# The two 16-head attention stages: output projection per 128 tokens in float32, key spread shared by two engines, epsilon inside the logarithm

## What was changed

- The projection weights stay in float32 (no split), and the transposed weighed values of a tile go to one float32 buffer (OS, two in turn) by one ScalarE copy; the low part on VectorE is gone.
- Each tile of 128 tokens is projected by 4 float32 products two steps after it, at the end of a step; the block of products after a chunk's last step is gone. The residual is formed per tile, in two pieces of 128x128, three steps after it; GpSimd adds a whole chunk to x from one of two buffers.
- The spread of the keys is divided: ScalarE writes two of the four masked copies with two scaled copies, then VectorE the other two.
- In layer 1 the scaling by 1/16 and the epsilon go into ScalarE's logarithm (scale and bias), and VectorE's instruction for them is gone; the Newton step after it is adjusted.
- The order of some of the norm's pieces within a step, and of the loop over chunks (two pairs in the loop, four chunks written out), differ.

```diff
+                        step_c(nc.vector.memset(spare[:, 1:2], 1e-6))
...
-            WO = st.WO = [res.take(f"WO{tag}_{i}", [P, DH, D], F32R) for i in range(2)]
-            WOf = place(f"WO{tag}_f", [P, DH, D], res.off - DH * D * 4)
+            WO = st.WO = res.take(f"WO{tag}", [P, DH, D])
...
-            groups = [[(w[k * P:(k + 1) * P, :], WQK[0][:, k], WQK[1][:, k], WQKf[:, k]) for k in range(DH)]
-                      + [(io[f"l{l}_wo"].rearrange("(k p) n -> p k n", p=P), WO[0][:], WO[1][:], WOf[:])]]
+            groups = [[(w[k * P:(k + 1) * P, :], WQK[0][:, k], WQK[1][:, k], WQKf[:, k]) for k in range(DH)]]
...
+                sp.dma_start(WO[:], io[f"l{l}_wo"].rearrange("(k p) n -> p k n", p=P)).then_inc(d_in.h, 16)
...
-                OH = work.take("OH" + tag, [P, DH, CH], F32R)
-                OL = work.take("OL" + tag, [P, DH, CH], F32R)
+                OS = [work.take(f"OS{tag}{i}", [P, DH, P]) for i in range(2)]
+                RTs = [RT, work.take("RT" + tag, [P, DH, CH])]
                 QKB, VBK, TR, O = BK[0], BK[1], (BK[2], BK[3]), O2[:, 0, 0:PAIRS * 2 * (DH1 + 1)]
+                PJ = O2[:, 1, 0:DH * P].rearrange("p (m t) -> p m t", m=DH)
...
                 def act_root(act, tt):
                     if l == 1:
-                        act.wait_ge(ss_eps.h, ss_eps.at(tt + 1))
-                        nc.scalar.activation(SS[:, 1], SS[:, 0], ACT.Ln).then_inc(ss_ln.h, 1)
+                        act.wait_ge(ss_sum.h, ss_sum.at(tt + 1))
+                        nc.scalar.activation(SS[:, 1], SS[:, 0], ACT.Ln, bias=spare[:, 1:2], scale=1.0 / DH1).then_inc(ss_ln.h, 1)
...
                         nc.vector.tensor_reduce(SS[:, 0], SQ[:], AXX, ALU.add).then_inc(ss_sum.h, 1)
-                        dve.wait_ge(ss_sum.h, ss_sum.at(tt + 1))
-                        nc.vector.tensor_scalar(SS[:, 0], SS[:, 0], 1.0 / DH1, 1e-6, ALU.mult, ALU.add).then_inc(ss_eps.h, 1)
...
-                def steps(step, end):
+                def steps(eng, step):
 
                     def body(c, p, more):
                         for t in range(1, TL):
                             step(c, t, p, more)
                         step(c + 1, 0, 1 - p, more, tail=True)
-                        end(c, more)
-                    return body
+
+                    body(0, 0, 2)
+                    with eng.Fori(0, NCH // 2 - 2) as j:
+                        body(2 * j + 1, 1, 2)
+                        body(2 * j + 2, 0, 2)
+                    body(NCH - 3, 1, 2)
+                    body(NCH - 2, 0, 1)
+                    body(NCH - 1, 1, 0)
...
-                        def out_t(pe, tt, t, back):
+                        def out_t(pe, tt):
 
                             pe.wait_ge(o_sb.h, o_sb.at(tt + 1))
-                            if back == 2:
-                                pe.wait_ge(pt_sb.h, pt_sb.at(2 * tt + 4))
+                            if isinstance(tt, int) and tt == NT - 1:
+                                pe.wait_ge(ot_hi.h, ot_hi.at(tt))
                             else:
-                                pe.wait_ge(ot_lo.h, ot_lo.at(tt))
+                                pe.wait_ge(pt_sb.h, pt_sb.at(2 * min(tt + 2, NT) if isinstance(tt, int) else 2 * tt + 4))
                             for g in range(DH):
                                 last = nc.tensor.transpose(TR_TO[:, g * P:(g + 1) * P], OT[:, 8 * g:8 * g + 8].rearrange("p h d -> p (h d)"), ident[:])
                             last.then_inc(ot_ps.h, 1)
 
-                        def project(m, half):
-
-                            cols = slice(half * CH // 2, (half + 1) * CH // 2)
-                            for k in range(DH):
-                                last = split3(O2[:, m, cols], WO[0][:, k, m * P:(m + 1) * P], WO[1][:, k, m * P:(m + 1) * P],
-                                              OH[:, k, cols], OL[:, k, cols], k == 0, k == DH - 1)
-                            return last
-
-                        def project_rest(c, more):
-                            pe.wait_ge(o_sb.h, o_sb.at(TL * (c + 1)))
-                            project(0, 0)
-                            pe.wait_ge(ot_hi.h, ot_hi.at(TL * (c + 1)))
-                            pe.wait_ge(ot_lo.h, ot_lo.at(TL * (c + 1)))
-                            for m in (1, 0):
-                                project(m, 1).then_inc(out_ready.h, 1)
+                        def project(tt, t):
+
+                            pe.wait_ge(ot_hi.h, ot_hi.at(tt + 1))
+                            pe.wait_ge(out_taken.h, out_taken.at(2 * tt))
+                            for m in range(DH):
+                                for k in range(DH):
+                                    last = nc.tensor.matmul(PJ[:, m], WO[:, k, m * P:(m + 1) * P], OS[t % 2][:, k], start=(k == 0), stop=(k == DH - 1))
+                            last.then_inc(out_ready.h, 1)
...
+                            f, cc = early(fr, nf, c, more)
+                            if t == 1:
+                                pe.wait_ge(out_taken.h, out_taken.at(2 * (tt - 2)))
+                                f.pe_mean(pe, cc)
                             if t == 3:
-                                f, cc = early(fr, nf, c, more)
+                                pe.wait_ge(out_taken.h, out_taken.at(2 * (tt - 2)))
                                 f.pe_var(pe, cc)
                             prev = (t - 1) % TL
                             if not first:
                                 weights_t(pe, tt - 1, prev, more or not tail)
                             if ahead(t, more, tail, 1):
                                 qk_t(pe, tt + 1, (t + 1) % TL)
-                            if t != 1 and not first:
-                                out_t(pe, tt - 2, (t - 2) % TL, 2)
+                            if past(tt, 2):
+                                out_t(pe, tt - 2)
                             if ahead(t, more, tail, 2):
                                 pe_v(pe, tt + 2, (t + 2) % TL, c + (t + 2) // TL, (p + (t + 2) // TL) % 2, False)
                             if not first:
-                                if t == 1:
-                                    pe.wait_ge(out_taken.h, out_taken.at(2 * c))
                                 weigh(pe, tt - 1, prev)
-                            if t == 1:
-                                f, cc = early(fr, nf, c, more)
-                                f.pe_mean(pe, cc)
-                            if tail:
-
-                                pe.wait_ge(ot_hi.h, ot_hi.at(tt - 2)); pe.wait_ge(ot_lo.h, ot_lo.at(tt - 2))
-                                f, cc = early(fr, nf, c - 1, more)
-                                pe.wait_ge(f_v.h, f.at(f_v, cc + 1))
-                                project(1, 0)
-                                out_t(pe, tt - 1, prev, 1)
+                            if past(tt, 2):
+                                if t == 1 and f.centred:
+                                    pe.wait_ge(f_d.h, f.at(f_d, cc + 1))
+                                if t == 3:
+                                    pe.wait_ge(f_v.h, f.at(f_v, cc + 1))
+                                project(tt - 2, t)
...
-                        def oh(tt, t, c):
+                        def oh(tt, t):
 
                             act.wait_ge(ot_ps.h, ot_ps.at(tt + 1))
-                            if t == 0:
-                                act.wait_ge(out_ready.h, out_ready.at(2 * c))
-                            nc.scalar.activation(OH[:, :, t * P:(t + 1) * P], TR_TO[:, 0:2 * P].rearrange("p (g q) -> p g q", g=2),
-                                                 ACT.Copy).then_inc(ot_hi.h, 1)
+                            act.wait_ge(out_ready.h, out_ready.at(tt - 1))
+                            nc.scalar.activation(OS[t % 2][:], TR_TO[:, 0:2 * P].rearrange("p (g q) -> p g q", g=2), ACT.Copy).then_inc(ot_hi.h, 1)
 
                         def q_t(tt, t):
                             act.wait_ge(t4_ps.h, t4_ps.at(tt + 1))
                             act.wait_ge(s_ready.h, s_ready.at(tt - 1))
                             nc.scalar.activation(QT[t % 2][:], TR_T4[:, 0:2 * P].rearrange("p (g q) -> p g q", g=2), ACT.Copy).then_inc(q_sb.h, 1)
+                            src = TR_T4[:, 2 * P:4 * P].rearrange("p (gb k) -> p gb k", k=T)
+                            kb = KB[t % 2][:].rearrange("p g b h k -> p (g b) h k")
+                            nc.scalar.activation(kb[:, :, 2], src, ACT.Copy, scale=hmask4[:, 2:3])
+                            nc.scalar.activation(kb[:, :, 3], src, ACT.Copy, scale=hmask4[:, 3:4]).then_inc(ka_sb.h, 1)
...
                         def spread_k(tt, t):
 
-                            dve.wait_ge(q_sb.h, q_sb.at(tt + 1))
+                            dve.wait_ge(ka_sb.h, ka_sb.at(tt + 1))
                             dve.wait_ge(s_ready.h, s_ready.at(tt - 1))
                             src = TR_T4[:, 2 * P:4 * P].rearrange("p (gb k) -> p gb k", k=T)
```

(103 more changed lines are left out.)

## The program it belongs to

```python
h = modulate(rmsnorm(x, norm1_w), sh_msa, sc_msa)
qkv = (h @ qkv_w.T).reshape(B, N, 3, H, D)
q, k, v = (qkv[:, :, 0], qkv[:, :, 1], qkv[:, :, 2])
q = rmsnorm(q, q_norm_w)          # v = mean(q*q); w * q * rsqrt(v + 1e-6), per head
k = rmsnorm(k, k_norm_w)
q_r, k_r = apply_rope3d(q[..., :ROPE_DIM], k[..., :ROPE_DIM], positions)
...
attn = jax.nn.softmax(jnp.einsum('bnhd,bmhd->bhnm', q, k) * scale, axis=-1)
o = jnp.einsum('bhnm,bmhd->bnhd', attn, v).reshape(B, N, C)
o = o @ proj_w.T + proj_b
x = x + g_msa * o
```

## Baseline

| what | us |
|---|---|
| median of 3 runs | 2256.51 (2255.77 to 2259.2) |
| the profiled execution, its own time | 2252.96 |
| its span in the profile | 2251.1 |
| TensorE busy over the span | 1965.9 (87%) |
| VectorE busy | 1442.6 (64%) |
| ScalarE busy | 972.8 (43%) |
| GpSimd busy | 818.7 (36%) |

### Profiler output for the unedited kernel

One profiled execution on the slowest core, in us unless ns is written; L12 is line 12 of the kernel. 1 busy time (PEld: TensorE's weight loads), 2 busy tenths in 40 slices (PEclk: granted clock), 3 DMA queues, 4 the chain that ended last, 5 costly groups with the idle time before them and its releaser, 6 DMA issues. The chain is left out here.

```text
span 2251.1 us, 40733 instructions
## 1 busy us (share of the span) xinstructions
PE 1965.9 (87%) x15142; PEld 1524.2 (68%) x15142; DVE 1442.6 (64%) x2121; ACT 972.8 (43%) x1599; POOL 818.7 (36%) x755
## 2 busy tenths in 40 slices
PE   5999999999988997677777799978898889998997
PEld 3788787887866775466555677756666667776674
DVE  3565665566664554688988566768888745553454
ACT  2444443443435665344545333324434456662222
POOL 2210211121023335566667333456666723440000
PEclk7999999999999999799999999998999989999998
DMA  4100000000010000100000000010000000003222
GB/s 172 67 2 1 2 1 2 1 1 1 2 38 24 0 0 1 43 2 0 0 0 1 25 0 0 0 38 2 1 0 0 2 29 0 0 0 102 84 66 75
DMA packets 25840, 44.30 MB, mean 20 GB/s; under 512 B 3952, under 2 KB 11952, under 8 KB 25584
## 3 DMA queue, kind: packets, MB, share of 16 engines
q1 hardware_dynamic: 25712, 42.48, 5.7%
HBM read 36.18 MB, written 6.29 MB: 19 GB/s over the span
## 5 line engine op out<-in xcount | busy, mean ns | idle before, releaser
L1168 DVE TENSOR_TENSOR Glb<-Gfb,Ghb 128x512 fp32r<-128x512 f32 x176 | 164.3, 942 | 103.7 <-ACT Ghb L1119 102.1
L321 POOL TENSOR_TENSOR Tm<-Dv,MOD 128x512 f32<-128x512 f32 x96 | 110.6, 1172 | 259.3 <-DVE Dv L378 167.7
L439 PE MATMUL bank<-HH,W1b 128*128 128x512 f32 x448 | 185.8, 415 | 14.1 <-PEq L1440 7.8
L459 POOL TENSOR_TENSOR spare<-RT 128x1 f32<-128x1 f32 x48 | 9.6, 200 | 491.1 <-DVE RT L450 491.1
L439 PE MATMUL O<-Ghb,W2b 128*128 128x512 f32 x352 | 144.3, 410 | 48.3 <-DVE Glb L1168 46.6
L440 PE MATMUL bank<-HL,W1b 128*128 128x512 f32 x448 | 178.9, 399 | 0.0
L441 PE MATMUL bank<-HH,W1b 128*128 128x512 f32 x448 | 178.5, 398 | 0.0
L310 POOL TENSOR_TENSOR XS<-Tm 128x512 f32<-128x512 f32 x48 | 70.6, 1472 | 236.6 <-ACT Tm L276 236.6
L441 PE MATMUL O<-Ghb,W2b 128*128 128x512 f32 x352 | 138.7, 394 | 0.0
L440 PE MATMUL O<-Glb,W2b 128*128 128x512 f32 x352 | 138.3, 393 | 0.0
L439 PEld LDWEIGHTS O<-Ghb,W2b 128*128 128x128 f32 x352 | 66.4, 188 | 82.6 <-DVE Glb L1168 64.8
(11 more groups left out here) (259 smaller groups left out, 5447.0 us busy)
## 6 DMA issues: line engine op xcount, KB each, us to landing
w<-l_w_dram SPq DMA_DIRECT2D x33, 256.0 KB, 3.6
wm<-w_mods_dram SPq DMA_DIRECT2D x6, 768.0 KB, 5.9
X<-xT_dram SPq DMA_DIRECT2D x16, 256.0 KB, 6.7
out_dram<-XO SPq DMA_DIRECT2D x8, 512.0 KB, 2.7
W2b_f<-l_w_dram SPq DMA_DIRECT2D x11, 256.0 KB, 5.1
WQK_f<-l_wqk_dram SPq DMA_DIRECT2D x8, 256.0 KB, 8.8
W1b_0f<-l_w_dram SPq DMA_DIRECT2D x8, 256.0 KB, 3.4
WV<-l_wv_dram SPq DMA_DIRECT2D x1, 1024.0 KB, 10.6
```

Source lines behind the costliest of these rows:

```text
L321: nc.gpsimd.tensor_tensor(Tm[:, k].rearrange("p (b t) -> p b t", t=T), Dv[:, k].rearrange("p (b t) -> p b t", t=T), m, ALU.mult).then_inc( ...
L439: nc.tensor.matmul(out, w_lo_ap, x_hi, start=first, stop=False)
L1168: nc.vector.tensor_tensor(Gl[m % gb][:], gf, Gh[m % gb][:].bitcast(F32), ALU.subtract).then_inc(g_lo.h, 1)
```

## Forecast, written ahead of the run

It took VectorE to bound layer 1's attention and TensorE's round layer 2's. 48 us from layer 1 and 24 us from layer 2 made 72 us off 2256.51: 2184 us, range 2152 to 2218 us.

## On the chip

Faster: a run takes 2.4% less time than it did.

| | us |
|---|---|
| before, median of 4 runs | 2256.86 (2255.77 to 2259.2) |
| after, median of 4 runs | 2204.2 (2202.17 to 2209.87) |
| ratio, 95% interval | 0.9764 (0.9742 to 0.9786) |
| the profiled execution's span after | 2200.9 (2251.1 before) |

What follows compares the result with a forecast made beforehand.

Steps and rivals of the forecast that it cites:

- Layer 2, forecast 24 us: Layer 2's attention: the 7.92 us block at each chunk's end goes, float32 products add 1.0 us a step; 24 us counted.
- the 31 us that the forecast had worked out: Layer 2: 3.9 us a chunk left after the added products, 31 us in 8 chunks, before VectorE catches up.
- Layer 1, forecast 48 us: Layer 1's attention: VectorE sets the pace and loses about 1.5 us a step, 48 us over 32 steps.
- should just fit: Layer 1: TensorE's added projection products fit, so nearly all of VectorE's 48 us is on the path.
- The way to a slower end: Both layers: serial spread and 1.4 us products cost 138 us against about 98 removed; 2296 us; slower by over 0.2%: 0.05.
- forecast to fit in ScalarE's gaps: Key spread: ScalarE's two more copies fit, as it is busy 111 of 280 us, and 147 of 300 in layer 1.

## Afterwards

### Why the prediction was right on the whole and wrong on layer 1

The measured 2204.2 us lie in the range given (2152 to 2218 us), 20 us above the point of 2184 us. Layer 1 gave 30 us less than forecast; that the total still lies in the range owes something to luck, as some 10 us of the measured gain of 52.7 us lie outside the two stages as traced or in the scatter between runs, and no term stood for them.

**Main cause.** The gain comes from two parts of the change that pay far more together than alone: the projection taken from a block at each chunk's end into the steps, and the epsilon taken off the way to ScalarE's logarithm. The projection alone gained 21 us (ratio 0.9903), the epsilon alone on the kernel before 4 to 5 us (0.9983, not clear of nothing), and both without the divided spread 48 us of 2259.48 us (0.9783); the whole change measures 0.9764. In the traces it is layer 1 where they need each other: there the projection alone cost 9.5 us, the epsilon alone gained 1.8, and both without the divided spread gained 18.3. In layer 2, which has no epsilon, the projection alone gained 18.4 us. What within the projection's part made it (the block gone, the low part gone, the residual per tile, the order of steps) was not tried one by one.

**Layer 2, forecast 24 us: right in size, in part by luck.** The forecast took the block at a chunk's end away, 7.92 us, and added 1.0 us of float32 products to each step. From the first to the last row maximum the stage lost 24.4 us, and the products took 0.91 us a step. Step by step it came out otherwise: the block's step lost 5.7 us (12.7 to 7.0) where 6.9 were forecast, the next two steps became 1.5 and 0.8 us longer where 1.0 each was forecast, and the step with the norm stayed at 9.8 us. The 7.92 us were not all products: for 2.87 of them TensorE was idle, waiting for VectorE's division of the chunk's last values.

```profile
1592.57 0.44 PE L1497 MATMUL bank<-ident,OTa 128*128 128x128 f32 x2 [2.87 <-DVE OTa L1677]
```

And of the 31 us that the forecast had worked out it took 7 off for the norm without a row for them. With the projection alone this layer lost 18.4 us; the rest may be the divided spread, counted there as nothing (with the spread put back on VectorE the layer took 8.0 us more), but layer 2 of kernels in which nothing of it was touched differed by 3.3 and 5.4 us, and the times of the whole kernel do not settle it. TensorE's mean granted clock in this layer's window went from 0.93 to 0.98; what that gave was not separated.

**Layer 1, forecast 48 us, measured 18.1 us: the step that failed.** It read from VectorE's busy share of 89% that VectorE sets the pace, and put what it loses, 1.5 us a step or 48 us, "nearly all of it on the path". The runs showed instead:

- The loss itself was mis-sized. From the first to the last row maximum VectorE's busy time fell by 28.3 us. Epsilon, low part and spread took 48.5 us off, but the residual in small pieces added 7.7 us (0.25 us a step, 0.17 estimated) and the three Newton instructions behind the row maximum 10.7 us, which no term had: one of them, 0.18 us at its shortest, took 1.05 us at a chunk's end and ended with GpSimd's addition to x.
- With the spread put back on VectorE, 0.53 us more a step, layer 1 took 304.9 instead of 305.2 us. A busy share of 89% was no limit.
- With the epsilon put back, layer 1 took 334.8 us, 29.6 us more, although the instruction was forecast at 21 us. With the same instruction added behind the logarithm, 6.9 us more. The place counted: it set what waits for the instruction and how long GpSimd holds it (811 against 332 ns on average).
- The forecast that TensorE's added products "should just fit" failed too. With the projection alone layer 1 took 332.7 us, 9.5 us longer than before: its short step went from 7.4 to 8.6 us. In the change it is 7.9 us.

What sets the pace of a short step is a round that goes through three engines. The timeline of all engines in the changed kernel's layer 1:

```profile
1016.98 0.69 DVE L1379 TENSOR_REDUCE SSa<-SQa 128x32 f32<-128x512 f32 x1 [1.26 <-ACT SQa L1348]
...
1017.70 0.32 ACT L1353 ACTIVATE SSa<-SSa,spare 128x32 f32<-128x32 f32 x1 [0.75 <-DVE SSa L1379]
1018.05 0.23 ACT L1355 ACTIVATE SSa<-SSa 128x32 f32<-128x32 f32 x1
1018.21 1.09 ACT L1600 ACTIVATE PTa<-bank 128x512 f32<-128x512 f32 x2
...
1018.86 0.66 PE L1467 MATMUL bank<-ident,QNa 128*128 128x128 f32 x4 [0.50 <-ACT PTa L1600]
...
1021.64 1.16 PE L1515 MATMUL O<-OSa,WOa 128*128 128x128 f32 x8
1022.56 0.70 PE L1326 MATMUL bank<-WQKa,HH 128*128 128x512 f32 x2
...
1024.23 0.60 ACT L1348 ACTIVATE SQa<-bank 128x512 f32<-128x512 f32 x1 [1.14 <-PE bank L1326]
1024.86 0.69 DVE L1379 TENSOR_REDUCE SSa<-SQa 128x32 f32<-128x512 f32 x1 [1.20 <-ACT SQa L1348]
```

Read it in a circle: sum, logarithm, exponential, copies of the weights, TensorE's transposes and, in its queue, values, weighing, projection and the next query and key product, then the squares and the next sum, 7.88 us later. Every idle time shown in it is ended by the stage just ahead. The products (0.92 us) lie on this round, and so does the epsilon where it stands ahead of the logarithm; the spread does not. With half of the products left out this short step went from 7.9 to 7.4 us, with the epsilon put back to 8.6, and with the spread put back it stayed at 7.9. The low part, which is not on the round as read here, was not tried alone.

The epsilon cost more than its length because GpSimd held it: with the epsilon put back it took 2.05 us instead of 0.18 us, ending with GpSimd's addition to x, in the step after a chunk's end. In the kernel before the same addition started 1.26 us ahead of the epsilon, which took 1.15 us and ended 0.04 us after it. In the kernel with the projection alone and in the one with the epsilon back, that step took 12.3 us; in the change, where the hold falls on an instruction behind the row maximum, 9.5 us. The Trainium skill, in "SBUF — State Buffer", section "Who interferes with whom", says that `tensor_scalar`, the epsilon's operation, can run in a mode that uses a port pair shared with GpSimd, and that the one that issues first then has the pair for its whole instruction while the other is blocked; the trace agrees, with the addition started 0.32 us ahead of the epsilon and the two ending at 1059.65 and 1059.68 us.

Gains in the short steps are not all kept: with half of the products left out a short step was 0.5 us shorter, the step with the norm 0.6 us longer, and layer 1 the same (304.6 us); TensorE's variance product then waited 1.85 instead of 1.10 us for the low part that GpSimd forms in the norm. The epsilon alone on the kernel before met the same wait, 2.42 instead of 2.12 us, and behind it a lower granted clock, 0.86 over the norm's step instead of 1.00. That is part of why it gained only 1.8 us in layer 1; what it would have gained at the full clock no run shows.

**The way to a slower end** (a spread in series and products at 1.4 us a step, 2296 us) did not come: the products took 0.91 us, and VectorE waited 15.0 us in 64 steps for ScalarE's copies, 0.23 us a step. The two copies were forecast to fit in ScalarE's gaps; to that extent they were waited for.

**Left open.** How the epsilon's 29.6 us divide between the hold and the lower clock after TensorE's idle time was not separated by a run. In the chunk read here the step with the hold was 2.9 us longer, and the step behind it, at a granted clock of 0.58 instead of 0.83, 3.6 us longer. Nor was the change tried without TensorE's wait for the residual of layer 1 in the step with the hold (2.42 us): no mean is formed there, and as the kernel reads the projection waits for the same count later in the step.

### What to carry to other kernels

A busy share, even of 89%, does not say that each microsecond taken from that engine comes back: follow the round of waits through all engines and ask of each removed instruction whether it stands on it, and what stands behind it in the next queue. Two parts of a change can be worth little alone and much together, so undo them one by one and also try them alone. An instruction's measured time can be in part the time that another engine holds it: taken away, it may leave that hold to its neighbour. Watch where a small VectorE instruction falls beside a long one of GpSimd; moving it a place can matter more than shortening it.

### What the runs showed of the hardware

A 128x32 VectorE instruction from SBUF to SBUF took 0.18 us alone and 2.05 us beside GpSimd's 2.34 us addition, ending 0.03 us after it. A two-input one of the same size (the Newton step) was held in the same way, 1.05 us, while the row maximum, a reduction that reads PSUM, was not (1.21 us beside the same addition).

TensorE's granted clock fell behind such waits. With the epsilon put back on VectorE, three chunks of layer 1, then the value product, the weighing, the projection and the next query and key product of the step behind the hold; below, the same two windows of the change:

```profile
1004.67:1135.89 131.22, 103.60 (x1115) 81.03 (x1111) 109.45 (x187) 67.34 (x147) 84.06 (x83) 0.88 0.00 1
...
1062.28:1070.29 8.01, 8.01 (x63) 7.03 (x62) 3.40 (x7) 3.35 (x7) 5.77 (x6) 0.51 0.00 0
```

```profile
999.24:1113.00 113.76, 95.76 (x1116) 74.91 (x1114) 98.04 (x175) 68.96 (x147) 84.06 (x82) 0.95 0.00 1
...
1049.71:1054.14 4.43, 4.43 (x64) 3.85 (x63) 3.92 (x8) 3.42 (x7) 3.52 (x4) 0.99 0.00 0
```

The mean clock over three chunks is 0.88 against 0.95 of full speed. After idle times of 2.17 and 2.65 us the same stretch of products took 8.01 us instead of 4.43 us, at a granted clock of 0.51 instead of 0.99, that is at the lower of the two levels, 1.2 instead of 2.4 GHz. The change has the first of these idle times too (2.42 us): its transposes right behind it took 1.97 us, where the same eight took 1.09 us in the next step, and the stretch above was at the full clock again.
